# Out_W with the gate folded into its columns for the last three batches

## The chip, the cores and the metric

The kernel runs on one core of a Trainium2 chip. The metric is the device time of one execution in microseconds (us). TensorE (PE) multiplies matrices, VectorE (DVE), ScalarE (ACT) and GpSimd (POOL) work elementwise, and SyncE (SP) and ACT issue the DMAs that carry tiles between the chip's memory and the on-chip tiles. Each engine runs its own list of instructions strictly in order and is held to the others by semaphores.

## The reference

The work is a linear attention block on x, with 8 batches of 256 tokens and 256 channels:

```python
xn = layer_norm(x, norm_g, norm_b)
q, k, v = xn @ Wq + bq, xn @ Wk + bk, xn @ Wv + bv   # 16 heads of 16 channels
q, k = softmax over a head's channels, softmax over the tokens
y = q @ (k^T v) per head
scale, shift = split(silu(emb) @ emb_W + emb_b)       # emb = gate = cond, one row per batch
h = layer_norm(y, sn_g, sn_b) * (1 + scale) + shift
return x + gate * (silu(h) @ out_W + out_b)
```

The last line is what matters here. The gate is one row of 256 numbers per batch, and it multiplies the columns of the product with out_W. The kernel adds gate * out_b to x ahead of time, so that at the end only x + gate * (s @ out_W) is left, with s = silu(h).

## The kernel before, in words

A batch is 2 tiles of 128 tokens by 256 channels (T = 2 tiles, C = 2 halves of the channels). A product in float32 is made of three products of a reduced 32-bit type: each operand is split into a high part (a rounded copy that ACT makes) and a low part (the difference, from DVE or POOL), and hi*hi, lo*hi and hi*lo are added up in PSUM. This is `project_tok` (line 288): six matmuls of 128x256 for one tile of tokens. The weights are split once at the start; for out_W, ACT writes `w_hi["o"]` (line 857) and POOL `w_lo["o"]` (line 999).

The batches run through a pipeline that is written out by hand. The loops `for b in range(1, L)` (L = 7) stand in every engine's program: in step b the engine works on the projections of batch b, the attention of batch b-1, the normalisation of an earlier one, and (from step 5 on) the output of batch b-5. After the loop comes a last stretch written instruction by instruction; in it the outputs of batches 2 to 7 are made. Batch 7 is finished in two halves of 128 tokens.

The way out of a batch in the kernel before:

- PE: `project_out(b)` (line 391) multiplies s of batch b with out_W into a PSUM bank; `project_out_last(t)` (line 411) does it for a half of batch 7.
- DVE: `gate_o(b)` (line 590) multiplies the bank with the gate into a tile `o_g`, in one 128x512 instruction.
- POOL: `add_residual(b)` (line 960) adds `o_g` to x, in one 128x512 instruction, since POOL does not read PSUM here. Batches 0 and 1 are added inside the loop, batches 2 to 6 at the very end (line 1022).
- SP: `for b in range(L)` (line 194) waits for that addition and issues the store of 256 KB. The stores stand in SP's list in the order of the batches.
- Batch 7: `finish_last(t)` (line 631) does both steps on DVE, a multiplication in PSUM and an addition into x, 128x256 each; ACT then issues a store of 128 KB for each half (line 898).

On POOL, a loop step holds `normalise_x` (line 914, waits for PE), `power_x`, `residual` (line 948, x + gate * out_b), `power_y` and `normalise_y` (line 940, feeds PE's `transpose_y` two steps later). On ACT, the loop ends with `half_h`; after the loop ACT goes through `mask_rec(L)`, loads the table that holds Silu (line 890), and computes `silu_whole(5)` and `silu_whole(6)` (line 820), each of which ends by writing `s_hi`. DVE's `split_s` (line 585) makes `s_lo` from it. In DVE's last stretch `split_s(5)` stands between the two halves of `scale_y_last`; behind them come `normalise_last` (its `yhat_l` feeds PE), the gates of batches 2 to 6 and the last splits, in the order of lines 714 to 728.

Of the kernel before, what the change touches and what calls it, by code (L numbers as in the profile page):

```python
# [7 lines left out]
F32 = mybir.dt.float32  # L8

F32R = mybir.dt.float32r  # L10
ALU = mybir.AluOpType
# [3 lines left out]
P = 128  # L15
# [4 lines left out]
def linear_attention_block(nc, x, cond, wq, wk, wv, emb_w, out_w, out_b, vectors, bqv, out):  # L20
# [16 lines left out]
    with ctx:  # L37
        def sb(name, shape, dt=F32):
            return ctx.enter_context(nc.sbuf_tensor(name, shape, dt))
# [4 lines left out]
        def sem(name):  # L44
            return ctx.enter_context(nc.semaphore(name))
# [3 lines left out]
        w_f = {n: sb(f"w{n}_f", [P, C, D]) for n in "qkv"}  # L49
        w_hi = {n: sb(f"w{n}_hi", [P, C, D], F32R) for n in "qkvo"}  # L50
        w_lo = {n: sb(f"w{n}_lo", [P, C, D], F32R) for n in "qkvo"}
        emb_sb = sb("emb_sb", [P, C, 2 * D])
        NV = 2 * B + 14
        vec = sb("vec", [P, NV])
# [108 lines left out]
        res_done, stored = sem("res_done"), sem("stored")  # L163
        last_done, last_stored = sem("last_done"), sem("last_stored")
        full_done = sem("full_done")
        yhat_l_done = sem("yhat_l_done")
        ve_l_done, rstd_l_done, gated_done = sem("ve_l_done"), sem("rstd_l_done"), sem("gated_done")
        silu_done = sem("silu_done")

        x_dram = x.rearrange("b (p t) d -> p b t d", t=T)  # L170
# [5 lines left out]
        @block.sync  # L176
        def _(sp):
            def weight(n, w):
                sp.dma_start(w_raw[n][:, :, :], w.rearrange("(c p) n -> p c n", p=P)).then_inc(w_in[n], 16)

            sp.dma_start(x_all[:, 0, :, :], x_dram[:, 0, :, :]).then_inc(x_in[0], 16)
            weight("k", wk)
            weight("v", wv)
            weight("q", wq)
            sp.dma_start(x_all[:, 1, :, :], x_dram[:, 1, :, :]).then_inc(x_in[1], 16)
            sp.dma_start(emb_sb[:, :, :], emb_w.rearrange("(c p) n -> p c n", p=P)).then_inc(emb_in, 16)
            sp.wait_ge(w_in["k"], 16)
            sp.dma_start(x_all[:, 2:4, :, :], x_dram[:, 2:4, :, :]).then_inc(x_in[2], 16)
            sp.dma_start(x_all[:, 4:B, :, :], x_dram[:, 4:B, :, :]).then_inc(x_in[3], 16)
            weight("o", out_w)  # L190
            sp.dma_start(gate_bc[:, :, :].rearrange("p b d -> p (b d)"),
                         cond.rearrange("b d -> (b d)").partition_broadcast(P)).then_inc(gate_in, 16)
            sp.dma_start(outb_bc[:, :], out_b.partition_broadcast(P)).then_inc(gate_in, 16)
            for b in range(L):
                sp.wait_ge(res_done, b + 1)
                sp.dma_start(out_dram[:, b, :, :], x_all[:, b, :, :]).then_inc(stored, 16)
            sp.wait_ge(stored, 16 * L)

# [13 lines left out]
        def _(pe):  # L212
# [178 lines left out]
            def project_out(b, tiles=range(T)):  # L391
                pe.wait_ge(s_hi_done, b + 1)
                pe.wait_ge(s_lo_done, b + 1)
                if b == 0:
                    pe.wait_ge(w_hi_done["o"], 1)
                    pe.wait_ge(w_lo_done["o"], 1)
                for t in tiles:
                    toks = slice(t * P, (t + 1) * P)
                    ins = project_tok(out_bank[b][:, t, :], lambda c: s_hi[:, b, c, toks],
                                      lambda c: s_lo[:, b, c, toks], "o")  # L400
                if T - 1 in tiles:
                    ins.then_inc(o_mm, 1)

# [7 lines left out]
            def project_out_last(t):  # L411
                pe.wait_ge(s_lo_done, L + t + 1)
                toks = slice(t * P, (t + 1) * P)
                project_tok(out_last[t], lambda c: s_hi[:, L, c, toks],
                            lambda c: s_lo[:, L, c, toks], "o").then_inc(o_mm, 1)

            pe.wait_ge(ones_done, 1)
            keep_busy(7)
# [72 lines left out]
        def _(dve):  # L491
# [98 lines left out]
            def gate_o(b):  # L590
                dve.wait_ge(o_mm, b + 1)
                if b >= 4:
                    dve.wait_ge(res_done, b - 3)
                dve.tensor_tensor(o_g[:, b % 4, :, :], out_bank[b][:, :, :],  # L594
                                  gate_bc[:, b, :].unsqueeze(1).to_broadcast([P, T, D]),
                                  ALU.mult).then_inc(o_g_done, 1)
# [28 lines left out]
            def split_s_last(t):  # L625
# [2 lines left out]
                dve.tensor_tensor(s_lo[:, L, :, toks], yt_last[t][:, :, toks],  # L628
                                  s_hi[:, L, :, toks].bitcast(F32), ALU.subtract).then_inc(s_lo_done, 1)

            def finish_last(t):
                dve.wait_ge(o_mm, L + t + 1)
                dve.tensor_tensor(out_last[t], out_last[t], gate_bc[:, L, :], ALU.mult).then_inc(gated_done, 1)
                dve.wait_ge(gated_done, t + 1)
                if t == 0:
                    dve.wait_ge(xres_done, B)
                dve.tensor_tensor(x_all[:, L, t, :], out_last[t], x_all[:, L, t, :],
                                  ALU.add).then_inc(last_done, 1)

            stats_x(0)  # L640
            dve.wait_ge(vec_in, 16)
# [79 lines left out]
            split_s(L - 1)  # L721
            gate_o(L - 3)
            split_s_last(0)
            gate_o(L - 2)
            split_s_last(1)
            gate_o(L - 1)
            finish_last(0)
            finish_last(1)

# [1 line left out]
        def _(act):  # L731
# [20 lines left out]
            def mask_rec(b):  # L752

                act.wait_ge(krec_done, b + 1)
                if b == 0:
                    act.wait_ge(mask_done, 3)
                else:
                    act.wait_ge(ctx_bd_done, b)
                for h in range(C):
                    nc.scalar.activation(rec_mask[:, h, :], head_mask[:, :, 0], ACT.Identity,  # L760
                                         scale=krec[:, h:h + 1]).then_inc(rec_mask_done, 1)
# [43 lines left out]
            def half_h(b):  # L805
                act.wait_ge(th_done, 2 * (b + 1))
                for h in range(C):
                    nc.scalar.activation(ps_s[:, h, :], ps_s[:, h, :], ACT.Identity, scale=h_scale[:, b, h:h + 1],
                                         bias=h_bias[:, b, h:h + 1]).then_inc(u_done, 1)
# [50 lines left out]
            for b in range(1, L):  # L860
                if b >= 3:
                    hi_s(b - 3)
                exp_q(b - 1)
                exp_k(b)
                hi_x(b + 1)
                if b + 3 < B:
                    moments_x(b + 3)
                if b >= 2:
                    tanh_h(b - 2)
                copy_v(b)  # L870
                copy_ek(b)
                mask_rec(b)
                moments_y(b - 1)
                if b >= 2:
                    half_h(b - 2)
                if b == 2:
                    act.wait_ge(affine_done, 2)
                    nc.scalar.activation(h_full[:, :, :], h_scale[:, L - 2:B, :], ACT.Identity,
                                         scale=2.0).then_inc(full_done, 1)
                    nc.scalar.activation(h_full_bias[:, :, :], h_bias[:, L - 2:B, :], ACT.Identity,  # L880
                                         scale=2.0).then_inc(full_done, 1)
# [5 lines left out]
            exp_q(L)  # L887
            copy_ek(L)
            mask_rec(L)
            nc.scalar.preload_act_table(ACT.Silu)  # L890
            act.wait_ge(full_done, 2)
            silu_whole(L - 2)
# [9 lines left out]
        def _(pool):  # L902
# [37 lines left out]
            def normalise_y(b):  # L940
                pool.wait_ge(nmr2_done, b + 1)
                if b >= 1:
                    pool.wait_ge(yt_mm, b)
                for t in range(T):
                    nc.gpsimd.tensor_scalar(yhat[:, t, :], y[:, b % 2, t, :], rstd2[:, b % 2, t:t + 1],  # L945
                                            nmr2[:, b % 2, t:t + 1], ALU.mult, ALU.add).then_inc(yhat_done, 1)
# [13 lines left out]
            def add_residual(b):  # L960
# [2 lines left out]
                nc.gpsimd.tensor_tensor(x_all[:, b, :, :], o_g[:, b % 4, :, :], x_all[:, b, :, :],  # L963
                                        ALU.add).then_inc(res_done, 1)


            res_at = {1: (0,), 2: (1,), 3: (2,), 4: (3,), 5: (4,), 6: (5, 6)}

# [33 lines left out]
            for b in range(1, L):  # L1002
                if b + 2 < B:
                    normalise_x(b + 2)
                if b + 3 < B:
                    power_x(b + 3)
                if b == 1:
                    pool.wait_ge(gate_in, 32)
                for r in res_at.get(b, ()):
                    residual(r)  # L1010
                power_y(b - 1)
                normalise_y(b - 1)
                if b >= LAG:
                    add_residual(b - LAG)
            residual(L)
            power_y(L - 1)
            normalise_y(L - 1)
            for t in range(T):
                pool.wait_ge(ve_l_done, t + 1)
                nc.gpsimd.tensor_tensor(rstd_l[:, t:t + 1], ve_l[:, t:t + 1], minus_half[:, t:t + 1],  # L1020
                                        ALU.pow).then_inc(rstd_l_done, 1)
            for b in range(L - 5, L):
                add_residual(b)


# [21 lines left out]
```

## Time and profile before

| | |
|---|---|
| time of the kernel before, median of 3 runs | 92.75 us (92.58 to 92.77) |
| the profiled execution: time | 92.86 us |
| the profiled execution: span in the trace | 91.1 us |
| granted clock of PE, mean | 1.0 of full speed |
| PE busy | 85.9 us, 94% of the span |
| stores of batches 2 to 6, issued by SP | 5 of 256 KB, the first at 83.38 us |

The span runs from the first to the last recorded event; 1.76 us of the execution's time lie outside it. All times in the trace count from the span's start. "Busy" of an engine says that an instruction was in it, and an idle engine costs something only where another one waits for it. In a row of the timeline the first number is the start, the second the length; "[1.21 <-PE ps_x L230]" behind a row says that the engine stood idle for 1.21 us before it and what released it.

### The profile page before, as it was taken

To read this page: it belongs to the slowest core of one execution; us is meant where nothing else is said; L and a number is where in the kernel's file an instruction comes from. 1 tells how busy PE (TensorE), PEld (TensorE's weight loads), DVE (VectorE), ACT (ScalarE), POOL (GpSimd) and SP (SyncE) were. 2 spreads that over 40 slices of the span, in tenths; PEclk is the share of its full clock that TensorE was granted. 3 is DMA by queue.
4 is the path that set the end of the run, shared out by engine and by line. 5 is a ranking of instruction groups with operands and counts; after the bars stand their busy time and mean duration, and the time that the engine had idled before them with its cause. 6 is when DMAs were issued, how large, how long until landed. Compare 5 with 4: busy or idle time off the path is not lost.

```text
span 91.1 us, 2069 instructions
## 1 busy us (share of the span) xinstructions
PE 85.9 (94%) x690; PEld 83.4 (92%) x690; DVE 70.4 (77%) x178; ACT 54.8 (60%) x153; POOL 59.3 (65%) x103
## 2 busy tenths in 40 slices
PE   5999999999999999999999999999999999999920
PEld 5987799999999999999999999999999898999910
DVE  0356999679997599899979969596949719999870
ACT  2405246928736977977997694848484499249200
POOL 6450055396995898299499658499839900879970
PEclk9999999999999999999999999999999999999999
DMA  2999998000000000000000000003000300000566
GB/s 21 310 328 324 348 428 362 24 0 0 0 4 0 11 0 0 0 4 0 0 7 0 0 0 0 7 0 115 0 0 0 115 11 4 0 0 9 221 252 209
DMA packets 4188, 7.09 MB, mean 78 GB/s; under 512 B 465, under 2 KB 1873, under 8 KB 4050
## 3 DMA queue, kind: packets, MB, share of 16 engines
q1 hardware_dynamic: 3744, 6.69, 20.9%
q10 hardware_dynamic: 434, 0.28, 1.0%
q8 instruction: 5, 0.08, 0.4%
q14 instruction: 5, 0.04, 0.2%
HBM read 4.87 MB, written 2.10 MB: 76 GB/s over the span
## 4 chain that ended last, share of the span: by engine, by line
PE 71%; POOL 14%; issue 9%; POOLq 1%; ACT 1%; ACTq 0%
PE ps_y L374 6%; PE ps_y L361 6%; POOL x_all L963 6%; PE ps_v L291 5%; PE ps_v L295 5%; PE ps_v L293 5%; PE ps_x L230 4%; PE ps_k L217 4%; PE ps_k L284 3%; PE ps_k L281 3%; PE ps_k L282 3%; PE ps_q L295 3%; PE ps_q L293 3%; PE ps_q L291 3%; PE ps_t L331 3%
## 5 line engine op out<-in xcount | busy, mean ns | idle before, releaser
L918 POOL TENSOR_SCALAR xhat<-x_all,rstd,nmr 128x256 f32<-128x256 f32 x14 | 8.1, 585 | 7.1 <-PE ps_x L230 6.9
L908 POOL TENSOR_TENSOR rstd<-ve,minus_half 128x2 f32<-128x2 f32 x8 | 5.6, 695 | 8.8 <-ACT nm L766 8.6
L956 POOL TENSOR_TENSOR x_all<-x_all,gob 128x512 f32<-128x512 f32 x8 | 10.2, 1281 | 0.6
L963 POOL TENSOR_TENSOR x_all<-o_g,x_all 128x512 f32<-128x512 f32 x7 | 8.8, 1286 | 0.5 <-DVE o_g L594 0.5
L374 PE MATMUL ps_y<-ctx_bd,eq 128*128 128x136 f32 x64 | 8.8, 281 | 0.1
L495 DVE BATCH_NORM_STATS2 st<-x_all 128x6 f32<-128x256 f32 x16 | 5.9, 412 | 3.7 <-DMA x_all<-in_x 3.7
L507 DVE SCALAR_TENSOR_TENSOR xt_lo<-ps_x,xt_hi 128x512 fp32r<-128x512 f32 x8 | 5.5, 692 | 3.6 <-ACT xt_hi L736 3.6
L374 PEld LDWEIGHTS ps_y<-ctx_bd,eq 128*128 128x128 f32 x64 | 8.0, 191 | 0.3 <-issue 0.3
L945 POOL TENSOR_SCALAR yhat<-y,rstd,nmr 128x256 f32<-128x256 f32 x14 | 7.7, 556 | 0.7
L281 PE MATMUL ps_k<-xt_hi,wk_hi 128*128 128x256 f32 x28 | 7.9, 304 | 0.0
L534 DVE TENSOR_REDUCE qmax<-ps_q 128x32 f32<-128x512 f32 x8 | 5.4, 675 | 3.2 <-PE ps_q L295 3.2
L749 ACT ACTIVATE ek<-ps_k,nkmax 128x256 f32<-128x256 f32 x16 | 7.4, 478 | 0.6 <-DVE nkmax L524 0.6
L781 ACT ACTIVATE v_tok<-ps_v 128x512 f32<-128x512 f32 x8 | 4.8, 597 | 4.3 <-PE ps_v L295 4.3
L361 PE MATMUL ps_y<-v_tok,ek_tok 128*128 128x128 f32 x56 | 7.4, 275 | 0.0
L282 PE MATMUL ps_k<-xt_hi,wk_lo 128*128 128x256 f32 x28 | 7.3, 281 | 0.0
L291 PE MATMUL ps_q<-wq_hi,xt_hi 128*128 128x256 f32 x32 | 7.0, 300 | 0.0
L291 PE MATMUL ps_v<-wv_hi,xt_hi 128*128 128x256 f32 x32 | 7.0, 299 | 0.0
L934 POOL TENSOR_TENSOR rstd<-ve,minus_half 128x2 f32<-128x2 f32 x7 | 4.9, 704 | 3.0 <-ACT nm L774 2.9
L361 PEld LDWEIGHTS ps_y<-v_tok,ek_tok 128*128 128x128 f32 x56 | 6.8, 191 | 0.0
L760 ACT ACTIVATE rec_mask<-head_mask,krec 128x8 f32<-128x8 f32 x16 | 4.0, 302 | 4.1 <-DVE krec L530 4.1
L295 PE MATMUL ps_v<-wv_lo,xt_hi 128*128 128x256 f32 x32 | 6.4, 281 | 0.0
L295 PE MATMUL ps_q<-wq_lo,xt_hi 128*128 128x256 f32 x32 | 6.4, 281 | 0.0
(166 smaller groups left out, 280.7 us busy)
## 6 DMA issues: line engine op xcount, KB each, us to landing
out<-x_all SPq DMA_DIRECT2D x7, 256.0 KB, 2.0
x_all<-in_x SPq DMA_DIRECT2D x1, 1024.0 KB, 8.8
gate_bc<-in_cond SPq DMA_DIRECT2D x1, 1024.0 KB, 10.0
x_all<-in_x SPq DMA_DIRECT2D x2, 256.0 KB, 3.9
emb_sb<-in_emb_W SPq DMA_DIRECT2D x1, 512.0 KB, 5.7
x_all<-in_x SPq DMA_DIRECT2D x1, 512.0 KB, 6.0
wk_raw<-in_Wk SPq DMA_DIRECT2D x1, 256.0 KB, 3.1
wv_raw<-in_Wv SPq DMA_DIRECT2D x1, 256.0 KB, 4.6
```

The lines of the kernel that those rows point to most:

```text
L281: mm(ps_k[:, h, :], w_hi["k"][:, c, cols], xt_hi[:, par, c, :], start=(c == 0), stop=False)
L282: mm(ps_k[:, h, :], w_lo["k"][:, c, cols], xt_hi[:, par, c, :], start=False, stop=False)
L291: mm(dst, hi(c), w_hi[n][:, c, :], start=(c == 0), stop=False)
L293: mm(dst, lo(c), w_hi[n][:, c, :], start=False, stop=False)
L295: ins = mm(dst, hi(c), w_lo[n][:, c, :], start=False, stop=(c == C - 1))
L361: ins = mm(dst[:, h, :], ek_tok[:, t, cols], v_tok[:, t, cols], start=(t == 0), stop=(t == T - 1))
L374: ins = mm(ps_y[:, t, h * HC * W:(h + 1) * HC * W], eq[:, b % 2, h, t * P:(t + 1) * P], ctx_bd[:, h, :, :], start=True, stop=True)
L749: nc.scalar.activation(ek[:, h, :], ps_k[:, h, :], ACT.Exp, bias=nkmax[:, h:h + 1], accum_out=ksum[:, h:h + 1]).then_inc(ek_done, 1)
L918: ins = nc.gpsimd.tensor_scalar(xhat[:, t, :], x_all[:, b, t, :], rstd1[:, b, t:t + 1], nmr1[:, b, t:t + 1], ALU.mult, ALU.add)
L945: nc.gpsimd.tensor_scalar(yhat[:, t, :], y[:, b % 2, t, :], rstd2[:, b % 2, t:t + 1], nmr2[:, b % 2, t:t + 1], ALU.mult, ALU.add).then_inc ...
L956: nc.gpsimd.tensor_tensor(x_all[:, b, :, :], x_all[:, b, :, :], gob[:, :].unsqueeze(1).to_broadcast([P, T, D]), ALU.add).then_inc(xres_don ...
L963: nc.gpsimd.tensor_tensor(x_all[:, b, :, :], o_g[:, b % 4, :, :], x_all[:, b, :, :], ALU.add).then_inc(res_done, 1)
```

## The change

For batches 5, 6 and 7 the gate is multiplied into the columns of out_W. Three sets of gated weights are made: POOL multiplies out_W with the gate (`gated_weight`), ACT makes the high part, POOL the low part (`gated_weight_lo`). For batches 6 and 7 these instructions stand in the loop (POOL: products in steps 1 and 2, low parts in steps 3 and 4; ACT: high parts in steps 2 and 3); for batch 5 they stand in the last stretch. The outputs of these batches then need only one addition on DVE from PSUM into x: `finish_next` for batches 5 and 6, a shorter `finish_last` for the halves of batch 7. POOL's `add_residual` and DVE's `gate_o` stay for batches 0 to 4. SP waits for DVE's addition in its stores of batches 5 and 6.

```diff
+        wg_f = {n: sb(f"wg{n}_f", [P, C, D]) for n in (B - 3, B - 2, B - 1)}
+        w_hi.update({n: sb(f"wg{n}_hi", [P, C, D], F32R) for n in (B - 3, B - 2, B - 1)})
+        w_lo.update({n: sb(f"wg{n}_lo", [P, C, D], F32R) for n in (B - 3, B - 2, B - 1)})
...
             for b in range(L):
-                sp.wait_ge(res_done, b + 1)
+                if b < L - 2:
+                    sp.wait_ge(res_done, b + 1)
+                else:
+                    sp.wait_ge(next_done, b - (L - 2) + 1)
                 sp.dma_start(out_dram[:, b, :, :], x_all[:, b, :, :]).then_inc(stored, 16)
...
+                if b == L - 2:
+                    pe.wait_ge(wg_lo_done, 3)
                 for t in tiles:
                     toks = slice(t * P, (t + 1) * P)
                     ins = project_tok(out_bank[b][:, t, :], lambda c: s_hi[:, b, c, toks],
-                                      lambda c: s_lo[:, b, c, toks], "o")
+                                      lambda c: s_lo[:, b, c, toks], b if b >= L - 2 else "o")
...
+            def finish_next(b):
+                dve.wait_ge(o_mm, b + 1)
+                dve.wait_ge(xres_done, b + 1)
+                dve.tensor_tensor(x_all[:, b, :, :], out_bank[b][:, :, :], x_all[:, b, :, :],
+                                  ALU.add).then_inc(next_done, 1)
+
             def finish_last(t):
                 dve.wait_ge(o_mm, L + t + 1)
-                dve.tensor_tensor(out_last[t], out_last[t], gate_bc[:, L, :], ALU.mult).then_inc(gated_done, 1)
-                dve.wait_ge(gated_done, t + 1)
                 if t == 0:
                     dve.wait_ge(xres_done, B)
...
             split_s_last(0)
-            gate_o(L - 2)
+            finish_next(L - 2)
             split_s_last(1)
-            gate_o(L - 1)
+            finish_next(L - 1)
             finish_last(0)
             finish_last(1)
...
                 if b >= 2:
                     half_h(b - 2)
+                if b in (2, 3):
+                    act.wait_ge(wg_f_done, b - 1)
+                    nc.scalar.activation(w_hi[L - 3 + b][:, :, :], wg_f[L - 3 + b][:, :, :],
+                                         ACT.Identity).then_inc(wg_hi_done, 1)
...
             mask_rec(L)
+            act.wait_ge(wg_f_done, 3)
+            nc.scalar.activation(w_hi[L - 2][:, :, :], wg_f[L - 2][:, :, :], ACT.Identity).then_inc(wg_hi_done, 1)
             nc.scalar.preload_act_table(ACT.Silu)
...
+            def gated_weight(b):
+                nc.gpsimd.tensor_tensor(wg_f[b][:, :, :], w_raw["o"][:, :, :],
+                                        gate_bc[:, b, :].unsqueeze(1).to_broadcast([P, C, D]),
+                                        ALU.mult).then_inc(wg_f_done, 1)
+
+            def gated_weight_lo(b):
+                pool.wait_ge(wg_hi_done, 3 if b == L - 2 else b - (L - 2))
+                nc.gpsimd.tensor_tensor(w_lo[b][:, :, :], wg_f[b][:, :, :], w_hi[b][:, :, :].bitcast(F32),
+                                        ALU.subtract).then_inc(wg_lo_done, 1)
...
                 normalise_y(b - 1)
+                if b in (1, 2):
+                    gated_weight(L - 2 + b)
+                if b in (3, 4):
+                    gated_weight_lo(L - 4 + b)
                 if b >= LAG:
                     add_residual(b - LAG)
             residual(L)
+            gated_weight(L - 2)
+            gated_weight_lo(L - 2)
             power_y(L - 1)
             normalise_y(L - 1)
...
-            for b in range(L - 5, L):
+            for b in range(L - 5, L - 2):
                 add_residual(b)
```

How the instructions stand on POOL after the loop. The names: `gob` is gate * out_b, `wg5_f` is out_W with batch 5's gate, `wg5_lo` its low part, `ve2` to `nmr2` belong to batch 6's normalisation, `o_g` are gated outputs. Before:

```order
L956 TENSOR_TENSOR x_all<-x_all,gob 128x512
L927 TENSOR_SCALAR ve2<-mv2 128x2
L929 TENSOR_SCALAR nm2<-mv2 128x2
L934 TENSOR_TENSOR rstd2<-ve2,minus_half 128x2
L937 TENSOR_TENSOR nmr2<-nm2,rstd2 128x2
L945 TENSOR_SCALAR yhat<-y,rstd2,nmr2 128x256 x2
L1020 TENSOR_TENSOR rstd_l<-ve_l,minus_half 128x1 x2
L963 TENSOR_TENSOR x_all<-o_g,x_all 128x512 x5
```

And in the changed program, on the same engine from the same instruction:

```order
L976 TENSOR_TENSOR x_all<-x_all,gob 128x512
L987 TENSOR_TENSOR wg5_f<-wo_raw,gate_bc 128x512
L993 TENSOR_TENSOR wg5_lo<-wg5_f,wg5_hi 128x512
L947 TENSOR_SCALAR ve2<-mv2 128x2
L949 TENSOR_SCALAR nm2<-mv2 128x2
L954 TENSOR_TENSOR rstd2<-ve2,minus_half 128x2
L957 TENSOR_TENSOR nmr2<-nm2,rstd2 128x2
L965 TENSOR_SCALAR yhat<-y,rstd2,nmr2 128x256 x2
L1056 TENSOR_TENSOR rstd_l<-ve_l,minus_half 128x1 x2
L983 TENSOR_TENSOR x_all<-o_g,x_all 128x512 x3
```

Two 128x512 operations have come in ahead of batch 6's normalisation, and two of the five additions at the end are gone.

The end of DVE's list, where `ps_t` and `ps_k` hold the products of batches 5 and 6 and `ps_v` and `ps_y` those of batch 7's halves. Before:

```order
L628 TENSOR_TENSOR s_lo<-ps_x,s_hi 128x2x128
L594 TENSOR_TENSOR o_g<-ps_t,gate_bc 128x512
L628 TENSOR_TENSOR s_lo<-ps_y,s_hi 128x2x128
L594 TENSOR_TENSOR o_g<-ps_k,gate_bc 128x512
L633 TENSOR_TENSOR ps_v<-ps_v,gate_bc 128x256
L637 TENSOR_TENSOR x_all<-ps_v,x_all 128x256
L633 TENSOR_TENSOR ps_y<-ps_y,gate_bc 128x256
L637 TENSOR_TENSOR x_all<-ps_y,x_all 128x256
```

And in the changed program, the end of DVE's list:

```order
L638 TENSOR_TENSOR s_lo<-ps_x,s_hi 128x2x128
L645 TENSOR_TENSOR x_all<-ps_t,x_all 128x512
L638 TENSOR_TENSOR s_lo<-ps_y,s_hi 128x2x128
L645 TENSOR_TENSOR x_all<-ps_k,x_all 128x512
L652 TENSOR_TENSOR x_all<-ps_v,x_all 128x256
L652 TENSOR_TENSOR x_all<-ps_y,x_all 128x256
```

The two gates of 128x512 have become additions in the same places, and the two multiplications of 128x256 are gone.

ACT around the load of the Silu table, where `rec_mask` belongs to batch 7's attention, `wg5_hi` is the high part of batch 5's gated weights and `ps_s` holds what goes through Silu. In the changed program (before, the row with `wg5_hi` is not there and the rest is the same):

```order
L801 ACTIVATE ek_tok<-ps_t 128x512
L774 ACTIVATE rec_mask<-head_mask,krec 128x8 x2
L909 ACTIVATE wg5_hi<-wg5_f 128x512
L910 ACT_TABLE_LOAD
L831 ACTIVATE ps_s<-ps_s,h_full_bias,h_full 128x256 x2
L839 ACTIVATE s_hi<-ps_s 128x512
```

One 128x512 copy has come in ahead of the table load, so the load and the first Silu stand behind it.

## Rows read from the trace of the kernel before

**Rows 1.** The page: busy time by engine, the chain by engine, traffic by slice.

```profile
PE 85.9 (94%) x690; PEld 83.4 (92%) x690; DVE 70.4 (77%) x178; ACT 54.8 (60%) x153; POOL 59.3 (65%) x103
...
GB/s 21 310 328 324 348 428 362 24 0 0 0 4 0 11 0 0 0 4 0 0 7 0 0 0 0 7 0 115 0 0 0 115 11 4 0 0 9 221 252 209
...
PE 71%; POOL 14%; issue 9%; POOLq 1%; ACT 1%; ACTq 0%
```

**Rows 2.** The chain that ended last, its last working piece: start, length.

```profile
85.81 1.29 POOL x_all L963
```

**Rows 3.** Timeline of the end: start, length, engine, line, out<-in.

```profile
81.91 0.53 DVE L621 TENSOR_SCALAR yhat_l<-ps_y,mv,rstd_l 128x256 f32<-128x256 f32 x1
...
82.07 6.25 POOL L963 TENSOR_TENSOR x_all<-o_g,x_all 128x512 f32<-128x512 f32 x5 [0.49 <-DVE o_g L594]
...
85.82 0.69 DVE L594 TENSOR_TENSOR o_g<-ps_k,gate_bc 128x512 f32<-128x512 f32 x1 [0.33 <-PE ps_k L295]
...
86.81 0.40 PE L295 MATMUL ps_y<-wo_lo,s_hi 128*128 128x256 f32 x2
...
87.35 0.42 DVE L633 TENSOR_TENSOR ps_y<-ps_y,gate_bc 128x256 f32<-128x256 f32 x1
...
87.80 0.42 DVE L637 TENSOR_TENSOR x_all<-ps_y,x_all 128x256 f32<-128x256 f32 x1
```

**Rows 4.** Timeline of single store issues: batch 4, then batch 7's second half, batch 6.

```profile
85.88 0.33 SPq L196 DMA_DIRECT2D out<-x_all  x1
...
88.26 0.38 ACTq L898 DMA_DIRECT2D out<-x_all  x1
88.34 0.33 SPq L196 DMA_DIRECT2D out<-x_all  x1
```

**Rows 5.** Stretches of the end: busy by engine, PE clock, DMA share, GB/s.

```profile
86.71:87.42 0.71, 0.50 (x5) 0.29 (x3) 0.68 (x3) 0.00 (x0) 0.71 (x2) 1.00 0.96 361
87.95:89.15 1.20, 0.00 (x0) 0.00 (x0) 0.28 (x1) 0.00 (x0) 0.37 (x1) 1.00 0.94 329
89.20:90.27 1.07, 0.00 (x0) 0.00 (x0) 0.00 (x0) 0.00 (x0) 0.00 (x0) 1.00 1.00 358
```

**Rows 6.** The page's DMA issues: count, KB each, us from issue to landing.

```profile
out<-x_all SPq DMA_DIRECT2D x7, 256.0 KB, 2.0
...
out<-x_all ACTq DMA_DIRECT2D x2, 128.0 KB, 2.1
```

**Rows 7.** Groups by shape: POOL's 128x512 with a broadcast operand, ACT's copy of weights.

```profile
L956 POOL TENSOR_TENSOR x_all<-x_all,gob 128x512 f32<-128x512 f32 x8 | 10.2, 1281 | 0.6
...
L857 ACT ACTIVATE wo_hi<-wo_raw 128x512 fp32r<-128x512 f32 x1 | 0.6, 633 | 0.0
```

**Rows 8.** Timeline of POOL in the loop and after it, the rows behind waits.

```profile
29.98 1.09 POOL L918 TENSOR_SCALAR xhat<-x_all,rstd,nmr 128x256 f32<-128x256 f32 x2 [1.21 <-PE ps_x L230]
...
35.11 1.09 POOL L945 TENSOR_SCALAR yhat<-y,rstd,nmr 128x256 f32<-128x256 f32 x2
...
45.64 1.09 POOL L918 TENSOR_SCALAR xhat<-x_all,rstd,nmr 128x256 f32<-128x256 f32 x2 [1.29 <-PE ps_x L230]
...
77.44 0.24 POOL L927 TENSOR_SCALAR ve<-mv 128x2 f32<-128x2 f32 x1 [4.69 <-DVE mv L578]
```

**Rows 9.** Timeline of PE in step 3: the transposes that read batch 1's yhat.

```profile
37.47 0.60 PE L387 MATMUL ps_s<-ident,yhat 128*128 128x128 f32 x4
```

**Rows 10.** Timeline of ACT in step 3, and of ACT and DVE around the table load.

```profile
35.62 0.60 ACT L813 ACTIVATE s_hi<-ps_s 128x512 fp32r<-128x512 f32 x1 [0.57 <-DVE ps_s L582]
...
75.11 1.28 ACT L890 ACT_TABLE_LOAD   x1
...
76.47 0.99 ACT L817 ACTIVATE ps_s<-ps_s,h_full_bias,h_full 128x256 f32<-128x256 f32 x2
...
77.50 0.60 ACT L825 ACTIVATE s_hi<-ps_s 128x512 fp32r<-128x512 f32 x1
...
78.76 0.68 DVE L587 TENSOR_TENSOR s_lo<-ps_s,s_hi 128x512 fp32r<-128x512 f32 x1
```

More of the change, by code:

```diff
@@ L165, in linear_attention_block @@
         full_done = sem("full_done")
+        wg_f_done, wg_hi_done, wg_lo_done = sem("wg_f_done"), sem("wg_hi_done"), sem("wg_lo_done")
         yhat_l_done = sem("yhat_l_done")
-        ve_l_done, rstd_l_done, gated_done = sem("ve_l_done"), sem("rstd_l_done"), sem("gated_done")
+        ve_l_done, rstd_l_done, next_done = sem("ve_l_done"), sem("rstd_l_done"), sem("next_done")
         silu_done = sem("silu_done")
@@ L414, in project_out_last @@
                 project_tok(out_last[t], lambda c: s_hi[:, L, c, toks],
-                            lambda c: s_lo[:, L, c, toks], "o").then_inc(o_mm, 1)
+                            lambda c: s_lo[:, L, c, toks], L).then_inc(o_mm, 1)
             pe.wait_ge(ones_done, 1)
@@ L629, in split_s_last @@
                                   s_hi[:, L, :, toks].bitcast(F32), ALU.subtract).then_inc(s_lo_done, 1)
+            def finish_next(b):
[3 more added lines that the diff above has]
+                                  ALU.add).then_inc(next_done, 1)
             def finish_last(t):
                 dve.wait_ge(o_mm, L + t + 1)
-                dve.tensor_tensor(out_last[t], out_last[t], gate_bc[:, L, :], ALU.mult).then_inc(gated_done, 1)
-                dve.wait_ge(gated_done, t + 1)
                 if t == 0:
                     dve.wait_ge(xres_done, B)
-                dve.tensor_tensor(x_all[:, L, t, :], out_last[t], x_all[:, L, t, :],
-                                  ALU.add).then_inc(last_done, 1)
+                dve.tensor_tensor(x_all[:, L, t, :], out_last[t], x_all[:, L, t, :], ALU.add).then_inc(last_done, 1)
             stats_x(0)
```

## The prediction

> **What bounds the kernel now.** I read the page first, then the chain of waits, the timeline of the last ten microseconds, and the traffic of that stretch in fine windows. The page says that PE is busy 94% of the span and that the chain runs over PE for 71% of it and over POOL for 14% [rows 1]: up to the end PE decides, and what is only in the loop costs nothing unless it holds PE up. At the very end the chain leaves PE: its last working piece is POOL's addition for batch 6 [rows 2]. The timeline shows two lines that end together. POOL does five additions back to back from 82.07 to 88.32. DVE waits for PE's last matmuls (86.81 + 0.40 = 87.21), multiplies at 87.35 and adds at 87.80, done at 88.22 [rows 3]. So the last two stores are issued within 0.1 us of each other, by ACT at 88.26 and by SP at 88.34 [rows 4].
>
> Behind the issues there is a third line, the traffic itself. The store of batch 4 is issued at 85.88 and its data moves from 86.71 to 87.42: 0.83 us from issue to data, 0.71 us for 256 KB, with all DMA engines full. The stores of batch 5 and of batch 7's first half together (384 KB) take 87.95 to 89.15, and the last two 89.20 to 90.27 [rows 4 to 6]. From the last byte to the end of the span (91.1) another 0.83 us pass, in which no engine works; I leave that unchanged.
>
> **What the change takes off the end.** Two of POOL's five additions go, at 6.25 / 5 = 1.25 us each [rows 3]. The third, for batch 4, still ends where its store was issued before, 85.88. Batch 5's addition is now DVE's, ahead of the row at 85.82, and ends before that; its store waits behind batch 4's in SP's list and goes out some 0.33 us later (the length of an issue, [rows 4]), at 86.2. Batch 6's gate ran from 85.82 to 86.51, in wait of PE [rows 3]; an addition of the same shape, with one operand in PSUM and one in on-chip memory as before, I take at the same 0.69 us, so its store is issued at about 86.55 instead of 88.34. Batch 7 loses a multiplication of 0.42 us per half, and more on the second half, because DVE is then free when PE ends: 87.21, plus 0.03 to start (what lies between 87.35 + 0.42 and 87.80), plus 0.42, is 87.66; issue at 87.70 instead of 88.26 [rows 3, 4].
>
> Read by issues alone, the gain would be 88.34 - 87.70 = 0.64 us. But now four stores stand behind batch 4's within 1.8 us, and the traffic becomes the bound. The sum: three stores of 256 KB at 0.71 are 2.13 us. For a half of batch 7 (128 KB) I take what it added to a store of 256 KB: 1.07 - 0.71 = 0.36 at least, 1.20 - 0.71 = 0.49 at most [rows 5]; two of them 0.72 to 0.98, in the middle 0.85. Together 2.98 us from 86.71, without a pause, since each issue plus 0.83 (the last one 88.53) comes before the traffic ahead of it is through. Last byte at 89.69 instead of 90.27: **0.58 us less**, between 0.45 and 0.71. PE's and DVE's line has some slack under it: the last half needs 0.4 us of traffic and could be issued about 0.7 us later without moving the end.
>
> **What the change adds, and what hides it.** Six POOL operations of 128x512 come in, three products and three low parts, 1.28 us each by the group with a broadcast operand [rows 7]. In steps 1 to 4 each comes behind `normalise_y`, where POOL waits for PE; the two tightest of these four gaps are 1.21 us (step 1) and 1.29 us (step 3) [rows 8]. So step 1's product makes the next `normalise_x` 0.07 us late. It passes down POOL's list to batch 1's yhat, done at 36.20, which PE reads at 37.47 [rows 8, 9]: 1.2 us of cover. If each took half as long again, that cover would still do. After the loop POOL is idle for 4.69 us until 77.44 [rows 8]; the product ends at 72.75 + 1.28 = 74.03, the low part waits for ACT's copy (about 75.7) and ends near 77.0, 0.4 us ahead of `power_y(6)`, which stands behind it. That is the one new wait on POOL.
>
> ACT's copies are 0.63 us each from on-chip memory [rows 7]. In step 2 the idle time before the next instruction is 0.57 us (the row at 35.62), in step 3 more; the 0.1 us that may be lost in step 2 only makes `exp_q` later, and the chain goes over ACT for 1% of the span alone [rows 1]. ACT's new waits for POOL's products are for work done microseconds earlier. Nothing in the loop reaches PE.
>
> The third copy is the place to watch. It stands ahead of the table load, so the load starts 0.63 later than 75.11, the first Silu at 77.10 instead of 76.47, and `s_hi` of batch 5 ends at 78.10 + 0.63 = 78.73. DVE's `split_s(5)` began at 78.76, after other work [rows 10]. So it is covered with 0.03 us to spare: I take zero, at most 0.1. If that cover goes, the price is full: DVE runs without a pause from there through `yhat_l` (81.91, which PE waits for) and the gates that feed POOL's three additions, so the batch 4 store and the start of the traffic move by the same amount.
>
> On that load the Trainium skill has a rule that speaks against the change. Its page "ScalarE: Activation LUTs", section "What ACT_TABLE_LOAD costs", says that every switch costs the load of 1283 ns and a drain of about 1380 ns. In this trace the load takes 1.28 us, and the first Silu starts 0.08 us behind it [rows 10]; no drain is seen. By the page the first Silu would come 1.4 us later than in my sum, by the row at 77.10. I go by the row, and keep the other as a rival.
>
> Sum against the profiled execution: 92.86 - 0.58 = 92.28 us. That execution was 0.11 us above the median of the runs (92.75), so on the scale of the medians **92.17 us**, from 92.04 to 92.30 by the two ends of the traffic. A difference of 0.2% (0.19 us) is about what a measurement of this kernel can tell from no change.
>
> **Rivals.**
>
> *The stores run faster in a queue* (0.14). Single stores may leave pauses at their starts and ends that a full queue fills. For it: the loads at the start reached 428 GB/s over a slice [rows 1], against 361 for a single store. Against it: the two pairs of stores, which overlapped, moved at 329 and 358 [rows 5]. At 428 GB/s the 1.05 MB take 2.45 us, the last byte lands at 89.16, 1.11 us earlier than before: 91.64.
>
> *The stores get in each other's way* (0.10). The slowest full slice of the start moved 310 GB/s [rows 1]. At that rate 1.05 MB take 3.38 us, until 90.09: 0.18 us less than before, 92.57, which is no change. Against it: no stretch of stores was that slow.
>
> *The table load waits* (0.08). Before, the load came behind a tiny operation of 128x8; now it comes behind a copy of 128x512. If ACT then stands still for as long again as the load itself takes (1.28 us), the first Silu starts at 78.38, `s_hi` ends at 80.01, and `split_s(5)` starts 1.28 us late. All of DVE's line, PE's last transposes, POOL's additions and the start of the traffic move by 1.28, the traffic still takes 2.98: 1.28 - 0.58 = 0.70 us slower, 93.45. It decides from a delay of 0.58 us on for no gain, from 0.77 us for slower. For it speaks only that the new neighbour is larger; against it, the 0.08 us behind the load. By the page's drain the delay would be about 1.4 us instead, an estimate from its figure.
>
> That the change does not do what it says could only be by the weights coming late to PE; the low part of batch 5 ends near 77.0, and PE reads it after batch 7's transposes, which wait for the `yhat_l` of 81.91 [rows 3]. I give that nothing.
>
> **How the numbers follow.** My forecast has 0.68, the faster stores 0.14, the hindered stores 0.10, the late table load 0.08. The range takes the forecast with its own ends, the half of the faster stores that lies nearer, and reaches the hindered ones: 91.85 to 92.60. Faster by over 0.2%: 0.68 + 0.14 = 0.82; within it: 0.10; slower: 0.08.
>
> **What would show it.** Right: in the new profile the loop's steps stand where they stood (POOL's row at 45.64 within 0.1 us), `split_s(5)` starts by 78.86, POOL's last additions are three and end near 85.85, DVE's last addition ends near 87.66, SP issues three stores between 85.9 and 86.9, and the DMA share stays at 1.0 from 86.7 to about 89.7. Wrong: a first Silu later than 77.2, a pause in the traffic between 87 and 89, a last store that moves well after 89.8, or PE idle in the loop.

## The result, and the profile after

The changed kernel takes 91.86 us in the median of 7 runs (91.75 to 92.25); the kernel before, timed beside it, 92.62 us (92.45 to 92.91, 7 runs). The ratio is 0.9926, 95% interval 0.9904 to 0.9948: faster by 0.76 us in the medians. A later session gave 0.9922 (0.9903 to 0.9942). The forecast of 92.17 had the direction and most of the size; the measured time lies 0.01 us inside the lower end of its range (91.85).

The page after, answering to [rows 1]: busy time, then the chain by engine.

```profile
PE 85.0 (94%) x690; PEld 82.5 (91%) x690; DVE 69.5 (77%) x176; ACT 56.4 (63%) x156; POOL 64.5 (72%) x107
...
PE 87%; DVE 5%; DMA 3%; POOL 1%; issue 1%; POOLq 0%
```

POOL works 5.2 us more and ACT 1.6 us more than before, and the kernel is faster: POOL has nearly left the chain, which now ends on PE and DVE (its last piece, answering to [rows 2], stands below). One caution for everything that follows: this trace runs 0.33 us ahead of the trace of before from the first microseconds on, before any changed instruction. It shows in POOL's second `normalise_x`, here and in the trace of before (start, length):

```profile
18.19 1.09 POOL L938 TENSOR_SCALAR xhat<-x_all,rstd,nmr 128x256 f32<-128x256 f32 x2
```

```profile
18.52 1.09 POOL L918 TENSOR_SCALAR xhat<-x_all,rstd,nmr 128x256 f32<-128x256 f32 x2
```

So places are compared after taking off 0.33 us. The end of the changed kernel, answering to [rows 3]:

```profile
81.58 0.54 DVE L631 TENSOR_SCALAR yhat_l<-ps_y,mv,rstd_l 128x256 f32<-128x256 f32 x1
...
81.75 3.77 POOL L983 TENSOR_TENSOR x_all<-o_g,x_all 128x512 f32<-128x512 f32 x3 [0.50 <-DVE o_g L604]
...
85.50 0.69 DVE L645 TENSOR_TENSOR x_all<-ps_k,x_all 128x512 f32<-128x512 f32 x1 [0.33 <-PE ps_k L303]
86.21 0.42 DVE L652 TENSOR_TENSOR x_all<-ps_v,x_all 128x256 f32<-128x256 f32 x1
86.92 0.42 DVE L652 TENSOR_TENSOR x_all<-ps_y,x_all 128x256 f32<-128x256 f32 x1 [0.28 <-PE ps_y L303]
```

`yhat_l`, POOL's first addition and batch 6's addition stand 0.32 to 0.33 us ahead of before, that is, where they stood. Two of POOL's additions are gone; DVE's last one now waits for PE and ends at 87.34, against 88.22 before. The issues, as single rows, answering to [rows 4]: SP's stores of batches 4, 5 and 6, and ACT's of batch 7's two halves.

```profile
85.54 0.33 SPq L204 DMA_DIRECT2D out<-x_all  x1
...
85.92 0.43 SPq L204 DMA_DIRECT2D out<-x_all  x1
...
86.39 0.45 SPq L204 DMA_DIRECT2D out<-x_all  x1
86.67 0.37 ACTq L918 DMA_DIRECT2D out<-x_all  x1
...
87.38 0.35 ACTq L918 DMA_DIRECT2D out<-x_all  x1
```

The chain of waits ends on DVE's last addition:

```profile
86.92 0.42 DVE x_all L652
```

And the traffic, answering to [rows 5]: the store of batch 3 alone, then everything from batch 4 on. A row gives the stretch and its length, then the busy time of PE, of its weight loads (PEld), of DVE, ACT and POOL, then the granted clock of PE, the DMA share and GB/s.

```profile
85.13:85.82 0.69, 0.69 (x8) 0.69 (x8) 0.36 (x2) 0.00 (x0) 0.38 (x1) 1.00 0.98 368
86.37:89.26 2.89, 0.51 (x5) 0.31 (x3) 0.69 (x2) 0.00 (x0) 0.00 (x0) 1.00 1.01 362
```

All engines that compute stop at 87.34 and the last store is issued at 87.38, but the DMA engines run without a pause, at a share of 1.01, from 86.37 to 89.26. The span ends 0.84 us after the last byte, as before (0.83). What the chain of waits names as the last work is not what the end waits for: the chain ends on an instruction, and the bound behind it is the queue of stores.

The added work, answering to [rows 8 and 10]: POOL behind `normalise_y` in step 1, `normalise_x` in step 3, and the start of batch 6's normalisation.

```profile
28.41 1.28 POOL L987 TENSOR_TENSOR wg_f<-wo_raw,gate_bc 128x512 f32<-128x512 f32 x1
29.68 1.09 POOL L938 TENSOR_SCALAR xhat<-x_all,rstd,nmr 128x256 f32<-128x256 f32 x2
...
45.32 1.09 POOL L938 TENSOR_SCALAR xhat<-x_all,rstd,nmr 128x256 f32<-128x256 f32 x2 [0.34 <-PE ps_x L238]
...
77.12 0.24 POOL L947 TENSOR_SCALAR ve<-mv 128x2 f32<-128x2 f32 x1 [0.48 <-DVE mv L588]
```

The wait of 1.21 us in step 1 is filled to the last bit, the one of 4.69 us ahead of batch 6's normalisation has shrunk to 0.48, and the three instructions shown behind these places start where they did, to 0.03 us, less the offset. ACT and DVE around the table load:

```profile
74.67 0.62 ACT L909 ACTIVATE wg_hi<-wg_f 128x512 fp32r<-128x512 f32 x1
...
75.31 1.28 ACT L910 ACT_TABLE_LOAD   x1
...
76.60 0.99 ACT L831 ACTIVATE ps_s<-ps_s,h_full_bias,h_full 128x256 f32<-128x256 f32 x2
...
77.62 0.60 ACT L839 ACTIVATE s_hi<-ps_s 128x512 fp32r<-128x512 f32 x1
...
78.44 0.68 DVE L597 TENSOR_TENSOR s_lo<-ps_s,s_hi 128x512 fp32r<-128x512 f32 x1
```

`s_hi` ends at 78.22 and DVE's split starts at 78.44, which is 78.76 less 0.32: the third copy is covered, with 0.22 us to spare. The first Silu starts 0.01 us behind the load.

### The profile page after: what moved, and what is told of

Same layout as the page of the kernel before. It is cut to its first block, busy times and chain, and to the rows that moved or that the text cites. A ratio compares the mean times of both kernels' runs of the same rounds, so it can differ in the third digit from the quotient of the medians.

```text
span 90.1 us, 2073 instructions
## 1 busy us (share of the span) xinstructions
PE 85.0 (94%) x690; PEld 82.5 (91%) x690; DVE 69.5 (77%) x176; ACT 56.4 (63%) x156; POOL 64.5 (72%) x107
## 4 chain that ended last, share of the span: by engine, by line
PE 87%; DVE 5%; DMA 3%; POOL 1%; issue 1%; POOLq 0%
PE ps_y L382 9%; PE ps_y L369 7%; PE ps_v L299 6%; PE ps_v L303 6%; PE ps_v L301 6%; PE ps_q L303 5%; PE ps_q L299 5%; PE ps_q L301 5%; PE ps_x L351 4%; PE ps_x L238 4%; PE ps_t L339 4%; PE ps_k L289 4%; PE ps_k L292 4%; PE ps_k L290 4%; DMA x_all<-in_x 3%; PE ps_s L395 3%
## 5 line engine op out<-in xcount | busy, mean ns | idle before, releaser
L983 POOL TENSOR_TENSOR x_all<-o_g,x_all 128x512 f32<-128x512 f32 x5 | 6.3, 1287 | 0.5 <-DVE o_g L604 0.5
L301 PE MATMUL ps_v<-wv_hi,xt_lo 128*128 128x256 f32 x32 | 6.4, 281 | 0.0
```

The source lines that it names most:

```text
L301: mm(dst, lo(c), w_hi[n][:, c, :], start=False, stop=False)
```

## The experiments

Theory A is the prediction's: the end of the kernel is the traffic of the last stores. Theory B is the reading by issues alone: the last store issued ends the kernel, and what moves behind it is hidden. Beside them stand the hidden cost of the new work, and the start. The first four kernels below were timed in one session beside the kernel before (92.49 us there, 92.62 us beside the changed kernel) and without the changed kernel; a difference between them and the changed kernel goes over two sessions, so the ratios and the places in the traces are compared too.

**Batch 5's store ahead of batch 4's** (store5_first)

```diff
-            for b in range(L):
+            for b in (0, 1, 2, 3, 5, 4, 6):
                 if b < L - 2:
                     sp.wait_ge(res_done, b + 1)
```

> The changed kernel with one edit: SP issues batch 5's store ahead of batch 4's. Theory A (the traffic ends the kernel): batch 5's addition is done at 84.84 in the changed kernel's trace, batch 4's only at 85.52, so the queue of stores starts right behind batch 3's data (about 85.8) instead of at 86.38, and the 2.88 us that the last five stores take end at about 88.7 instead of 89.26: 0.55 us faster than the changed kernel, about 91.3. Theory B (the last issue ends the kernel, the traffic is hidden): the last issue stays where it was, 87.37, no difference to the changed kernel, 91.86.

Measured: 91.31 us (91.23 to 91.75, 5 runs), ratio to the kernel before 0.9876 (0.9855 to 0.9897). POOL's second `normalise_x` starts at 18.63 in this trace, 0.44 us later than in the changed kernel's. With that taken off, the end of POOL's and DVE's work stands where it was, and so does the last issue (87.82 - 0.44 = 87.38):

```profile
87.82 0.35 ACTq L918 DMA_DIRECT2D out<-x_all  x1
```

The stretches of batch 2's store and of all behind it:

```profile
84.16:85.04 0.88, 0.88 (x10) 0.88 (x9) 0.88 (x3) 0.85 (x3) 0.88 (x2) 1.00 0.78 293
85.56:89.13 3.57, 1.76 (x15) 1.56 (x14) 1.59 (x4) 0.00 (x0) 0.40 (x1) 1.00 1.01 366
```

The pause between batch 3's data and the next is gone: six stores run in one piece. The traffic ends at 89.13 - 0.44 = 88.69 in place of 89.26, 0.57 us earlier. By the times the gain over the kernel before is 1.18 us, where the changed kernel has 0.70 to 0.76, so the one line is worth 0.42 to 0.48 us. Theory A (0.55) holds to about a tenth of a microsecond, theory B falls. This version beats both kernels.

**Without the stores of batches 5 and 6** (no_store56; those batches are left out of the output)

```diff
-            for b in range(L):
+            for b in range(L - 2):
...
-            sp.wait_ge(stored, 16 * L)
+            sp.wait_ge(stored, 16 * (L - 2))
```

> The changed kernel without the stores of batches 5 and 6 (those two batches are left out of the output). Theory A: 512 KB less in the last queue; batch 7's second half, issued at 87.37, then moves from 88.20 to 88.56 instead of ending at 89.26: 0.70 us faster than the changed kernel, about 91.15. Theory B: the last issue and so the end stay, 91.86.

Measured: 91.22 us (91.06 to 91.58, 5 runs), ratio 0.9868 (0.9847 to 0.9889). Batch 4's store, then batch 7's halves, and the issue of the second half:

```profile
86.71:87.42 0.71, 0.52 (x5) 0.31 (x3) 0.42 (x2) 0.00 (x0) 0.00 (x0) 1.00 0.96 361
87.91:88.30 0.39, 0.00 (x0) 0.00 (x0) 0.00 (x0) 0.00 (x0) 0.00 (x0) 1.00 0.90 305
88.60:89.02 0.42, 0.00 (x0) 0.00 (x0) 0.00 (x0) 0.00 (x0) 0.00 (x0) 1.00 0.87 293
...
87.72 0.35 ACTq L918 DMA_DIRECT2D out<-x_all  x1
```

With 512 KB taken out of the queue the halves run alone, with pauses before them, and the end comes earlier with the same last issue: this trace starts at 18.55, 0.36 us later than the changed kernel's, so the issue stands at 87.36 and the last byte at 88.66, 0.60 us earlier; by the times it is 0.51 to 0.57 us. Theory B falls here too. Theory A's 0.70 was 0.1 to 0.2 too much: the last half took 0.42 us and not 0.36, and its data came 0.88 us behind its issue and not 0.83. The run also shows what less traffic could still give the reordered kernel: less than 0.1 us, since from there on the last half, and with it PE's and DVE's line, is the bound.

**The weights made and not used** (weights_only)

The edit puts these lines of the change, and ACT's copies for batches 6 and 7, into the kernel before.

```diff
+                if b in (1, 2):
+                    gated_weight(L - 2 + b)
+                if b in (3, 4):
+                    gated_weight_lo(L - 4 + b)
...
+            gated_weight(L - 2)
+            gated_weight_lo(L - 2)
...
+            act.wait_ge(wg_f_done, 3)
+            nc.scalar.activation(w_hi[L - 2][:, :, :], wg_f[L - 2][:, :, :], ACT.Identity).then_inc(wg_hi_done, 1)
```

> The kernel before, with the three sets of gated weights made exactly as in the change (six POOL operations, three ACT copies) and used by nobody. If the making is hidden, as predicted: the time of the kernel before, within 0.1 us. Rival: the making costs something, so that the change's gain is what is left of a larger one; then this is slower than before by that cost, 0.2 us or more.

Measured: 92.48 us (12 runs) against 92.49 (23 runs), ratio 1.0000 (0.9984 to 1.0016). Nine operations, 9.6 us of engine time, cost nothing that can be measured; the interval allows 0.15 us at most.

**Two sets in place of three** (two_sets)

```diff
-            finish_next(L - 2)
+            gate_o(L - 2)
...
-            gated_weight(L - 2)
-            gated_weight_lo(L - 2)
...
-            for b in range(L - 5, L - 2):
+            for b in range(L - 5, L - 1):
                 add_residual(b)
```

> The change for batches 6 and 7 alone; batch 5 keeps DVE's gate and POOL's addition, and no third set is made. Theory A: POOL's fourth addition ends near 86.8 on the changed kernel's scale, batch 5's store follows, batch 6's store waits behind it in SP's list; the traffic from 87.5 on is two stores of 256 KB and two of 128 KB, about 2.15 us, end near 89.65 instead of 89.26: 0.4 us slower than the changed kernel, about 92.25. Theory B: DVE's line and the last issue (87.37) are as in the changed kernel, so is the time, 91.86.

Measured: 92.47 us (92.22 to 92.62, 12 runs), ratio 0.9994 (0.9982 to 1.0007). This is a miss in the sum: slower than the changed kernel by 0.6 us and no gain over the kernel before, where theory A had promised 0.35 us less than before. Theory B (no difference to the changed kernel) is wrong by the whole amount. The stretches of batch 4's store and of all behind it:

```profile
86.35:87.04 0.69, 0.48 (x5) 0.27 (x3) 0.41 (x2) 0.00 (x0) 0.37 (x1) 1.00 0.95 356
87.53:89.69 2.16, 0.00 (x0) 0.00 (x0) 0.00 (x0) 0.00 (x0) 0.00 (x0) 1.00 1.00 358
```

The place was as expected (end at 89.69 for 89.65, traffic 2.16 us for 2.15), on a trace that starts with 18.14 where the changed kernel's had 18.19. The pause of half a microsecond behind batch 4's data is still there, and with it most of what the kernel before lost. By the traces 0.2 us of gain should be left (before_again, below, ends at 90.02 with a start 0.12 later); the interval of the times, 0.18% down (0.17 us) to 0.07% up, ends just short of it. Why the times show less than the traces stays open. Of the change's gain the third set carries the larger part either way: some 0.5 of 0.7 us by the traces, nearly all by the times.

**Two more copies ahead of the table load** (copy_thrice)

```diff
+            for k in range(2):
+                nc.scalar.activation(spare[k][:, :, :], wg_f[L - 2][:, :, :], ACT.Identity)
             nc.scalar.preload_act_table(ACT.Silu)
```

> The changed kernel with two more copies of batch 5's gated weights on ACT, into tiles that nobody reads, ahead of the load of the Silu table. The prediction's account (the cover of the third copy is short, behind it the price is full): in the changed kernel the high part of batch 5's s ends at 78.22 and DVE's split starts at 78.44, 0.22 us of cover; two copies add 2 x 0.52 = 1.04 us, so the split starts 0.83 late, and with it DVE's line, POOL's last additions, batch 4's store and the traffic: 0.8 us slower than the changed kernel, about 92.7, no faster than the kernel before. Rival (the traffic at the end has slack that takes the delay up): 0.2 us slower at most, about 92.0.

Measured: 92.87 us (12 runs) against 91.97 for the changed kernel and 92.67 for the kernel before in the same session; ratio to before 1.0023 (1.0006 to 1.0040).

```profile
75.25 1.14 ACT L912 ACTIVATE spare<-wg_f 128x512 fp32r<-128x512 f32 x2
...
76.40 1.28 ACT L913 ACT_TABLE_LOAD   x1
...
77.69 0.99 ACT L832 ACTIVATE ps_s<-ps_s,h_full_bias,h_full 128x256 f32<-128x256 f32 x2
...
79.35 0.69 DVE L598 TENSOR_TENSOR s_lo<-ps_s,s_hi 128x512 fp32r<-128x512 f32 x1 [0.77 <-ACT s_hi L840]
...
82.67 3.77 POOL L986 TENSOR_TENSOR x_all<-o_g,x_all 128x512 f32<-128x512 f32 x3 [0.49 <-DVE o_g L605]
```

The split now waits 0.77 us for ACT and starts 0.85 late (78.50 in after_again, which has the same start); the kernel pays 0.9. The rival, that the queue's slack takes the delay up, falls: POOL's additions (82.67 in place of 81.81 in after_again) and with them the issue of batch 4's store (86.47 in place of 85.61) move by 0.86 us too.

**More POOL work in the loop** (pool_more)

```diff
+                if b in (1, 2, 3, 4):
+                    nc.gpsimd.tensor_tensor(spare[b - 1][:, :], w_raw["o"][:, 0, :], gate_bc[:, b, :], ALU.mult)
                 if b in (1, 2):
                     gated_weight(L - 2 + b)
```

> The changed kernel with one more POOL product of 128x256 (0.74 us by POOL's row for that shape) in each of the loop's steps 1 to 4, next to the gated weights, into tiles that nobody reads. The prediction's account (about 1.2 us of cover on the way from POOL to PE's transposes in each step): step 1's delay of 0.8 is covered, but POOL's idle time no longer takes up the sum, so by step 3 the third yhat comes some 0.2 us after PE could take it: 0 to 0.3 us slower than the changed kernel. Rival 1 (POOL's list already holds PE up in the loop): each of the four operations shows, 4 x 0.74, about 3 us slower. Rival 2 (POOL is far from any bound): no difference.

Measured: 92.12 us (92.03 to 92.18, 6 runs) against 91.97 (91.77 to 92.03, 6 runs). The waits of this kernel name the place; the changed kernel has no such row (engine, line, waited for, us, times, longest):

```profile
PEld ps_s L396 <- POOL yhat L966: 0.2, 1, 0.2
```

PE's transposes of the fourth `yhat`, here and in after_again, whose trace starts alike (18.29 and 18.27):

```profile
53.05 0.66 PE L396 MATMUL ps_s<-ident,yhat 128*128 128x128 f32 x4
```

```profile
52.90 0.60 PE L395 MATMUL ps_s<-ident,yhat 128*128 128x128 f32 x4
```

Four operations of 0.74 us cost 0.15: PE waits once for a `yhat`, as the account of the cover had it, but one step later than expected, for the fourth and not the third (whose transposes start at 45.08 in place of 45.06). Rival 1 falls clearly; rival 2 falls by little in the times, whose ranges meet at 92.03, and by PE's wait in the trace. POOL's cover in the loop is real, and by step 4 these operations have used it up.

**The two kernels once more** (after_again, before_again; no edit)

> The changed kernel itself. Its trace ran 0.33 us ahead of the trace of the kernel before from the first batches on, ahead of any changed instruction. Theory (it differs from run to run: PE's first matmuls run longer or shorter): its runs spread over 0.4 us, as those of the kernel before do, the median is 0.6 to 0.8 us below the kernel before, and the start of POOL's second normalise_x lies anywhere from 18.1 to 18.6. Rival (the changed program starts faster): it lies at 18.2 again, while the kernel before stays at 18.5.

> The kernel before itself, for its trace. Theory (the start differs from run to run): POOL's second normalise_x starts anywhere from 18.1 to 18.6; the end of the traffic follows it. Rival (the changed program starts faster): 18.5 as in the trace of before. The time against itself: no difference.

Measured: 91.97 us (91.77 to 92.03, 6 runs) for the changed kernel, ratio 0.9922; 92.66 us (10 runs) for the kernel before, ratio to itself 1.0005 (0.9991 to 1.0020). POOL's second `normalise_x` in before_again, then in after_again:

```profile
18.26 1.09 POOL L918 TENSOR_SCALAR xhat<-x_all,rstd,nmr 128x256 f32<-128x256 f32 x2
```

```profile
18.27 1.10 POOL L938 TENSOR_SCALAR xhat<-x_all,rstd,nmr 128x256 f32<-128x256 f32 x2
```

The kernel before started at 18.52 in one trace and at 18.26 in another; over all traces the place lies between 18.07 and 18.63. So the offset belongs to the run. These two traces start alike and can be laid on each other. The traffic in before_again (batch 4, then the rest) and in after_again (all of it):

```profile
86.46:87.15 0.69, 0.49 (x5) 0.28 (x3) 0.66 (x3) 0.00 (x0) 0.69 (x2) 1.00 0.97 365
87.71:90.02 2.31, 0.00 (x0) 0.00 (x0) 0.26 (x1) 0.00 (x0) 0.35 (x1) 1.00 0.95 337
```

```profile
86.45:89.31 2.86, 0.51 (x5) 0.30 (x3) 0.69 (x2) 0.00 (x0) 0.00 (x0) 1.00 1.01 362
```

The same 1.05 MB begin at the same time and end 0.71 us apart. Of that 0.56 us is the pause from 87.15 to 87.71, in which the DMA engines waited for POOL's next addition. The other 0.14 us lies in shorter gaps between the stores, 0.69 + 2.31 = 3.00 us in pieces against 2.86 us in one queue: the DMA share is 0.95 in the piece of 2.31 us and 1.01 in the queue.

## Why the prediction was right

- *The mechanism.* Theory A was tried from three sides, with the stores reordered, with stores left out, and with the third set taken back; in the first the end of the traffic came out within 0.02 us of what it gave, in the second 0.1 us short, in the third 0.1 us beyond it, and by the times all three are off by 0.1 to 0.3 us. The chain alone would have led to theory B, which fails in all three.
- *The size.* The sum was 0.58 us less; measured 0.71 in traces that start alike, 0.70 and 0.76 in the medians of the two sessions. The mis-sized term of the sum is the traffic from batch 4's store on: 2.98 us forecast from stores that ran alone or in pairs, 2.86 to 2.89 measured. In one queue there were no gaps between the stores (share 1.01). That was the first rival's mechanism, but at 362 GB/s it is far from its 428.
- *The level.* 92.17 was counted down from a median of 92.75; beside the changed kernel the kernel before had 92.62. The rest of the miss, 0.13 of 0.31 us, lies in that. The measured time is below both ends of the forecast itself (92.04 to 92.30) and in the range only because the range took in half of the faster stores. That it is in by 0.01 us is luck, since the median of the kernel before lay anywhere from 92.49 to 92.75 in the sessions.
- *The moves at the end.* POOL's three additions (81.75 + 3.77 + 0.33 = 85.85 for 85.85) and DVE's last addition (87.34 + 0.33 = 87.67 for 87.66) came where they were put. Batch 6's store came 0.17 us late (86.39 + 0.33 = 86.72 for 86.55), since SP was still issuing batch 5's, which took 0.43 us and not 0.33; behind a full queue that cost nothing. One reading was wrong without harm: the row of [rows 2], 85.81 to 87.10, is POOL's fourth addition, for batch 5; the one for batch 6 is the fifth, which ends at 88.32, as the sum had it.
- *The copy ahead of the table load.* Expected covered with 0.03 us to spare; it had 0.22. The load moved by 0.52 and not 0.63, because the copy overlaps with the end of `mask_rec` by 0.1, and the first Silu follows the load more closely (0.01 us instead of 0.08). That the price behind the cover is full, copy_thrice shows.
- *The drain.* The Trainium skill's page "ScalarE: Activation LUTs", section "What ACT_TABLE_LOAD costs", adds a drain of about 1380 ns to each load that switches to another set of functions. No such time is seen here: in the changed kernel the load starts 0.02 us behind a copy of 128x512 and the first Silu 0.01 us behind the load; in copy_thrice it is 0.01 us both times. The trace decides, and the rival of the late table load is out: the first Silu comes at 76.60 + 0.33 = 76.93, ahead of the 77.2 that would have spoken for it.
- *The loop.* weights_only shows the making at 0.0 us, to 0.15. The cover of 1.2 us from POOL to PE's transposes held: with 0.74 us more in each of four steps, 0.15 us came through.

## What to carry to other kernels

When the last instructions end in stores, draw the DMA share in windows of a quarter of a microsecond and look for pauses: a store that becomes ready earlier fills one, and the order in which stores are issued can be worth nearly as much as the work that is saved (0.4 to 0.6 us here for one line). The chain of waits stops at the last instruction; whether an issue or the queue behind it ends the kernel is seen only in the traffic. And work that is added in front of a table load or another one-time step is free only as far as the next consumer has been waiting for something else; measure that slack, since behind it the price is full.

## What the runs showed that was not expected

The start of the kernel varies from run to run by up to 0.56 us (18.07 to 18.63 in POOL's second `normalise_x`), nearly as much as this change moves the end. PE's products with `wk_raw` took longer in the trace that started later (start, length; before, then after):

```profile
5.32 1.72 PE L247 MATMUL ps_t<-wk_raw,coef 128*128 128x256 f32 x4
```

```profile
4.74 1.13 PE L255 MATMUL ps_t<-wk_raw,coef 128*128 128x256 f32 x4
```

The ten traces agree on this. In the three with the earliest starts (18.07 to 18.19) each of these four products takes 0.38 us, but for one of 0.48; in the three with the latest (18.52 to 18.63) they take 0.59 to 0.63 us, but for one of 0.44. Where they end late, at about 7.0 us, PE's next transposes start late, at 6.75 to 6.88 in place of 6.36 to 6.50. The granted clock of PE reads 1.0, its full 2.4 GHz, in these stretches of all of them, so it does not tell the two apart; why the products took longer stays open.
